# Two small transfers sent earlier on the sync engine's queue, in a fused attention and feed-forward kernel

## The chip, the cores and the metric

The kernel runs on one core of a Trainium2 chip. The metric is the device time of one execution in microseconds (us), the median of the runs shown.

## What is computed

The input `x` has 8 batches of 128 tokens and 512 channels. Cut to what matters here:

```
h  = x @ cond_weight[id_b].T                      # one of 8 matrices per batch
q, k, v = h @ wq.T, h @ wk.T, h @ wv.T            # 32 query heads, 8 key heads, 16 wide
q, k = rope(q), rope(k)
s  = q k^T / 4, causal mask                       # 128 x 128 per head and batch
x  = x + softmax(s) v @ wo.T
y  = x @ W.T + b + 2 * (x @ lora_A[id2_b]) @ lora_B[id2_b]
g, u = qlinear(y, gate), qlinear(y, up)           # 4-bit weights plus rank 32 terms
out = x + qlinear(silu(g) * u, down)
```

All sums are in float32; operands of the large matmuls are split into a high and a low part.

## The kernel before

The work is done in two halves (`for i in range(HALVES)`) of four batches each. Every engine has its own program, written out by hand, and the engines meet only at semaphores. SyncE (SP in the profile) does no arithmetic: its program is one list of DMA issues with waits between them. It runs through that list strictly in order, so a wait holds everything that is written behind it.

In the attention stage of a half, the softmax is computed from transposed scores. TensorE first multiplies plain scores (L956, L960), VectorE takes their maxima over the keys (`maxima`, L716), TensorE transposes the maxima of a batch (`turn_max`, L967), and VectorE writes their negative into the tile `shift` (`store_shift`, L727), which has two buffers, for even and odd batches. SyncE then copies the 32 rows of `shift` as two 8 KB DMAs into rows of the packed queries `q4`, in the arena (`load_shift(b)`, L316 to L322, the DMA at L320). The transposed scores (`scores_turned`, L983) multiply these rows with the packed keys, so the maximum is subtracted inside the matmul; ScalarE takes the exponential of their result (L488), GpSimd masks it (L626), and TensorE forms the weighted values (L996) and the row sums (L1006). The first transposed scores of a batch wait for its shift:

```
if s % 8 == 0:
    pe.wait_ge(s_srow[b % 2], 32 * (2 * i + b // 2 + 1))
```

TensorE runs ahead by one batch with the plain scores: the maxima of batch 1 are turned in the middle of batch 0's transposed scores, those of batch 2 in the middle of batch 1's. Between groups, dummy matmuls on a constant tile (`keep_warm`, L886) are placed by the table `WARM`.

Two other kinds of loads stand in SyncE's list beside the shift rows:

- `load_lora()` (L307 to L314): for each of the four batches, a value is read from `ids_sb` into registers (L310), and the batch's adapter matrices go to `loraA` (L311) and `loraB` (L313), 64 KB each. They are used after attention, in the matmuls L1083 and the copy L504.
- the resident weights of the feed-forward stage, in the first half only, in three rounds through a common staging region (L335 to L348). Round 0 is `gB` and `dB` (704 KB and 256 KB, L343). ScalarE copies it out with L404 and L405, behind its last attention copies (L495). `load_w2` (L324) and the rounds 1 and 2 come later.

Of the kernel before, what the change touches and what calls it, by code (L numbers as in the profile page):

```python
# [18 lines left out]
NB = B // HALVES  # L19
# [33 lines left out]
def adaln_attn_ffn(nc, xT, ids, cond_w, proj_w, wo_w, c2_w, c2_b, c2_A, c2_B, gu_q, dn_q, scales,  # L53
                   gA, uA, gB, uB, dA, dB, rope_tab, eye, key_rows, mask_q, mask_k, out):
    with ExitStack() as ctx:
# [89 lines left out]
        def f(ap):  # L145
            return ap.bitcast(F32)
# [116 lines left out]
        def _(sp):  # L263
# [10 lines left out]
            for i in range(HALVES):  # L274
# [32 lines left out]
                def load_lora():  # L307
                    sp.wait_ge(s_pack, (i + 1) * 16 * 3 * ROT)
                    for b in range(NB):
                        a = sp.value_load(ids_sb[0:1, B + i * NB + b:B + i * NB + b + 1], min_val=0, max_val=SLOTS - 1)  # L310
                        sp.dma_start(loraA[:, b, :, :].rearrange("p k r -> p (k r)"),  # L311
                                     c2_A[bass.ds(a, 1)].rearrange("a p n -> p (a n)")).then_inc(s_la, 16)
                        sp.dma_start(loraB[32 * b:32 * b + 32, :],  # L313
                                     c2_B[bass.ds(a, 1)].rearrange("a r n -> r (a n)")).then_inc(s_lb, 16)  # L314

                def load_shift(b):  # L316
                    sp.wait_ge(s_shift, i * NB + b + 1)
                    for r in range(2):
                        row = 64 * r + 3
                        sp.dma_start(f(q4[row:row + 1, :, :, S * b:S * b + S]),  # L320
                                     f(shift[4 * GROUPS * r:4 * GROUPS * r + 4 * GROUPS, b % 2, :])
                                     ).then_inc(s_srow[b % 2], 16)  # L322

                def load_w2():  # L324
                    sp.wait_ge(s_ST, (i + 1) * 8 * NB)
                    sp.dma_start(stage_flat[:, 0:2048], c2_w).then_inc(s_w2raw, 16)

                load_shift(0)
                load_lora()
                if i:  # L330
                    for b in range(1, NB):
                        load_shift(b)
                    load_w2()
                else:
                    for r, parts in enumerate([[(0, gB), (IP, dB)], [(0, uB), (IP, dA)], [(0, gA), (512, uA)]]):  # L335

                        sp.wait_ge(s_reshi, (1, 3, 7)[r])
                        if r:
                            sp.wait_ge(s_reslo, 2 * r)
                        else:  # L340
                            sp.wait_ge(s_wolo, 1)
                        for at, src in parts:
                            sp.dma_start(stage_flat[:, 2048 + at:2048 + at + src.shape[1]],  # L343
                                         src).then_inc(s_raw[r + 1], 16)
                        if r == 0:
                            for b in range(1, NB):
                                load_shift(b)
                            load_w2()  # L348
                    sp.wait_ge(s_reshi, 8)
                    sp.wait_ge(s_reslo, 5)  # L350
# [299 lines left out]
        def _(dve):  # L650
# [23 lines left out]
            for i in range(HALVES):  # L674
# [88 lines left out]
                def read_next(count):  # L763
                    for _, n in zip(range(count), todo):
                        read(n)
# [108 lines left out]
        def _(pe):  # L874
# [16 lines left out]
            for i in range(HALVES):  # L891
# [146 lines left out]
                def issue_next(count):  # L1038
                    for _, n in zip(range(count), todo):
                        issue(n)  # L1040
# [195 lines left out]
```

## Time and profile before

| | before |
|---|---|
| median of 3 runs | 402.8 us (400.79 to 403.09) |
| profiled execution | 405.43 us |
| its span, first to last instruction | 402.6 us |
| TensorE busy | 370.1 us (92%) |
| VectorE busy | 235.7 us (59%) |
| ScalarE busy | 157.5 us (39%) |
| GpSimd busy | 155.4 us (39%) |
| mean share of the DMA engines in use by SyncE's queue | 32.0% |
| mean granted TensorE clock | 0.961 of full |

The profile describes one execution. Its own time is 2.8 us above its span; the rest of the time lies outside the instructions. All times of day in the text are microseconds from the start of the span. TensorE is called busy while a matmul is in its pipeline, so its share says that it is seldom empty, not that it is at its peak.

### The profile page before, as it was taken

Reading aid. Unit: us, or ns where it says so; the run is one execution under the profiler, and the core shown is the slowest. Engines: PE = TensorE matmul, PEld = TensorE weight load, DVE = VectorE, ACT = ScalarE, POOL = GpSimd, SP = SyncE. Lnnn points to the kernel's source line nnn. Section 1 sums busy time; section 2 is a strip of 40 time slices with the busy share of each in tenths; the row PEclk is TensorE's granted clock in tenths of the full one; section 3 lists DMA queues with packets and bytes.
Section 4 is the critical chain, followed back from the end, with each engine's and each line's share of the span. In section 5 each row is a group of like instructions: output and inputs, shape, how many; then the busy total and the mean of one; then the engine's idle time right before and its main releaser. Section 6 shows DMA issues by size and latency. Waiting matters only on the chain.

```text
span 402.6 us, 5121 instructions
## 1 busy us (share of the span) xinstructions
PE 370.1 (92%) x1856; PEld 260.0 (65%) x1856; DVE 235.7 (59%) x361; ACT 157.5 (39%) x274; POOL 155.4 (39%) x154
## 2 busy tenths in 40 slices
PE   6999987889989999999999997988899999999893
PEld 2988432223777888887899853422287788888682
DVE  0068685844635579995422777583531548999315
ACT  1256144442633267673002322445331326676200
POOL 6035953566760013324033372457765001424200
PEclk9899989988989999999999998896999999999999
DMA  7953731003213634345084272000502043433002
GB/s 224 409 184 129 264 88 69 3 1 106 87 55 126 241 104 147 115 131 211 0 240 180 78 285 70 15 2 3 209 22 84 0 156 118 145 112 124 0 0 105
DMA packets 21130, 46.72 MB, mean 116 GB/s; under 512 B 2674, under 2 KB 8690, under 8 KB 19826
## 3 DMA queue, kind: packets, MB, share of 16 engines
q1 hardware_dynamic: 18514, 45.28, 32.0%
q10 hardware_dynamic: 2592, 1.13, 1.1%
q8 instruction: 14, 0.23, 0.2%
q14 instruction: 10, 0.08, 0.1%
HBM read 36.31 MB, written 2.10 MB: 95 GB/s over the span
## 4 chain that ended last, share of the span: by engine, by line
PE 72%; DVE 9%; DMA 5%; POOL 5%; issue 3%; ACT 2%; SPq 2%; ACTq 1%; DVEq 0%; POOLq 0%
PE bank L1118 10%; PE bank L1117 10%; PE bank L879 6%; PE bank L880 5%; PE bank L881 5%; PE bank L1147 4%; PE bank L1148 4%; PE bank L1006 4%; PE bank L910 4%; DVE nrm L736 3%; PE bank L996 3%; DMA bias<-in_c_b_dram 3%; PE bank L1122 2%; PE bank L886 2%; PE bank L956 2%
## 5 line engine op out<-in xcount | busy, mean ns | idle before, releaser
L1117 PE MATMUL bank<-arena,wf 128*128 128x512 f32 x176 | 68.5, 389 | 0.0
L1118 PE MATMUL bank<-arena,wf 128*128 128x512 f32 x176 | 68.5, 389 | 0.0
L626 POOL TENSOR_SCALAR_AFFINE_SELECT slots<-slots 128x512 f32<-128x512 f32 x64 | 38.8, 635 | 41.2 <-ACT slots L488 41.1
L488 ACT ACTIVATE slots<-bank 128x512 f32<-128x512 f32 x64 | 33.7, 603 | 47.1 <-PE bank L983 47.0
L716 DVE TENSOR_REDUCE mx<-bank 128x4 f32<-128x512 f32 x64 | 41.0, 682 | 17.2 <-PE bank L960 16.6
L517 ACT ACTIVATE wf<-stage 128x512 fp32r<-128x512 int32 x32 | 20.1, 634 | 57.7 <-PE bank L1122 40.4
L646 POOL TENSOR_TENSOR xc<-slots,xc 128x512 fp32r<-128x512 f32 x8 | 11.0, 1375 | 78.7 <-ACT xc L534 78.7
L736 DVE RECIPROCAL nrm<-bank 128x128 f32<-128x128 f32 x32 | 28.1, 916 | 21.5 <-PE bank L1006 21.5
L1118 PEld LDWEIGHTS bank<-arena,wf 128*128 128x128 f32 x176 | 33.0, 188 | 6.9
L1117 PEld LDWEIGHTS bank<-arena,wf 128*128 128x128 f32 x176 | 33.0, 188 | 6.9
L836 DVE SCALAR_TENSOR_TENSOR slots<-slots 128x512 f32<-128x512 f32 x22 | 32.7, 1485 | 0.8
L646 POOL TENSOR_TENSOR arena<-slots,arena 128x512 fp32r<-128x512 f32 x14 | 19.9, 1424 | 29.6 <-ACT arena L534 29.6
L825 DVE TENSOR_SCALAR wf<-stage 128x512 fp32r<-128x512 int32 x34 | 17.3, 517 | 20.8 <-PE bank L1148 13.6
L983 PE MATMUL bank<-arena,k 64*128 64x512 f32 x64 | 23.5, 526 | 4.3 <-ACT slots L488 2.9
L956 PE MATMUL bank<-maskr 64*128 64x512 f32 x64 | 22.2, 487 | 3.6 <-DVE mx L716 3.4
L983 PEld LDWEIGHTS bank<-arena,k 64*128 64x128 f32 x64 | 10.1, 207 | 23.0 <-ACT slots L488 10.3
L1147 PE MATMUL bank<-arena,wf 128*128 128x512 f32 x56 | 22.2, 397 | 2.8 <-DVE wf L825 2.8
L1006 PE MATMUL bank<-slots,ones 128*32 128x512 f32 x128 | 20.0, 701 | 2.3 <-DVE nrm L736 2.3
L1148 PE MATMUL bank<-arena,wf 128*128 128x512 f32 x56 | 21.8, 390 | 0.0
L996 PE MATMUL bank<-slots,vpad 128*32 128x512 f32 x128 | 20.0, 697 | 2.0 <-POOL slots L626 2.0
L886 PE MATMUL bank<-warm 128*128 128x512 bf16 x64 | 19.5, 442 | 1.1 <-DVE warm L651 1.1
L848 DVE SCALAR_TENSOR_TENSOR slots<-bank,slots 128x512 f32<-128x512 f32 x22 | 15.2, 692 | 7.3 <-ACT slots L542 7.3
(137 smaller groups left out, 774.2 us busy)
## 6 DMA issues: line engine op xcount, KB each, us to landing
stage<-in_gu_q_dram SPq DMA_DIRECT2D x22, 512.0 KB, 3.8
stage<-in_dn_q_dram SPq DMA_DIRECT2D x10, 512.0 KB, 3.2
raw<-in_cond_w_dram SPq DMA_DIRECT2D x4, 1024.0 KB, 8.4
arena<-arena SPq DMA_DIRECT2D x16, 256.0 KB, 2.5
stage<-in_cond_w_dram SPq DMA_DIRECT2D x3, 1024.0 KB, 7.6
arena<-slots SPq DMA_DIRECT2D x8, 256.0 KB, 2.4
stage<-in_c_w_dram SPq DMA_DIRECT2D x2, 1024.0 KB, 4.8
out_dram<-slots SPq DMA_DIRECT2D x8, 256.0 KB, 4.9
```

Source lines behind the costliest of these rows:

```text
L488: nc.scalar.activation(slots[:, n, :], bank[ST_BANK[(8 * b + n) % 3]][:, :], ACT.Exp, scale=QK_SCALE).then_inc(s_exp, 1)
L626: nc.gpsimd.affine_select(out=p, in_=p, compare_op=ALU.is_ge, fill=0.0, base=0, pattern=[[0, GROUPS], [1, S]], channel_multiplier=-1).then ...
L716: nc.vector.tensor_reduce(mx[:, b % 2, 4 * t:4 * t + 4, j], bank[at][:, :].rearrange("p (g k) -> p g k", g=4), AX_X, ALU.max).then_inc(s_m ...
L736: nc.vector.reciprocal(nrm[:, b % 2, S * j:S * j + S], bank[1][:, S * j:S * j + S]).then_inc(s_rec, 1)
L836: nc.vector.scalar_tensor_tensor(out=u, in0=th, scalar=0.5, in1=u, op0=ALU.mult, op1=ALU.mult).then_inc(s_h, 1)
L983: mm(ps[:, :], k4[rows, g % 4, tokens], q4[rows, g % 4, :, tokens], start=True, stop=True).then_inc(s_ST, 1)
L996: last = mm(bank[0][32 * m:32 * m + 32, :], vpad[:, b, 2 * m + c, :], slots[:, ST_ORDER.index(2 * m + c), :], start=(c == 0), stop=(c == 1 ...
L1006: last = mm(bank[1][32 * m:32 * m + 32, :], ones2[:, c, :], slots[:, ST_ORDER.index(2 * m + c), :], start=(c == 0), stop=(c == 1), tile_po ...
L1117: mm(ps[w][:, :], wt[:, w, k, :], xb[:, 0, k, :], start=(k == 0), stop=False)
L1118: mm(ps[w][:, :], wt[:, w, k, :], xb[:, 1, k, :], start=False, stop=(k == KB - 1))
L1147: mm(bank[4 + o][:, :], wt, hid(n, 0), start=(n == 0), stop=False)
L1148: last = mm(bank[4 + o][:, :], wt, hid(n, 1), start=False, stop=(n == I_TILES - 1))
```

## The change

The two DMAs of `load_shift(1)` move ahead of `load_lora()`, in both halves. Those of `load_shift(2)` move, in the first half, ahead of round 0 of the resident loads (`gB`, `dB`); in the second half they stay directly behind the LoRA loads. `load_shift(3)` stays where it was. No other engine's program changes.

```
                 load_shift(0)
+                load_shift(1)
                 load_lora()
+                load_shift(2)
                 if i:
-                    for b in range(1, NB):
-                        load_shift(b)
+                    load_shift(3)
                     load_w2()
                 else:
...
                         if r == 0:
-                            for b in range(1, NB):
-                                load_shift(b)
+                            load_shift(3)
                             load_w2()
```

On SyncE, in the first half, behind the shift rows of batch 0 (the first two rows; L310 and L311 are the first of the LoRA loads):

```order
 L320 DMA arena<-shift 1x16x128 [waits s_shift]
 L320 DMA arena<-shift 1x16x128
+L320 DMA arena<-shift 1x16x128 [waits s_shift]
+L320 DMA arena<-shift 1x16x128
 L310 TENSOR_LOAD ids_sb [waits s_pack]
 L310 ISA x2
```

Batch 1's pair now stands where the first LoRA load stood, and its wait for `s_shift` holds all eight LoRA loads. The second half has the same difference at this place.

On SyncE, in the first half, at the end of the LoRA loads (`in_gB_dram`, `in_dB_dram` are round 0 of the resident loads):

```order
 L311 DMA loraA<-in_c_A_dram 128x128
 L313 DMA loraB<-in_c_B_dram 32x512
-L343 DMA stage<-in_gB_dram 128x1408 [waits s_wolo,s_reshi]
-L343 DMA stage<-in_dB_dram 128x512
 L320 DMA arena<-shift 1x16x128 [waits s_shift]
 L320 DMA arena<-shift 1x16x128
-L320 DMA arena<-shift 1x16x128 [waits s_shift]
-L320 DMA arena<-shift 1x16x128
+L344 DMA stage<-in_gB_dram 128x1408 [waits s_wolo,s_reshi]
+L344 DMA stage<-in_dB_dram 128x512
 L320 DMA arena<-shift 1x16x128 [waits s_shift]
 L320 DMA arena<-shift 1x16x128
```

Before, round 0 stood directly behind the LoRA loads and ahead of batch 1's rows; now it stands behind the wait for batch 2's rows and ahead of batch 3's.

## Rows read from the trace of the kernel before

**Rows 1.** The page: the chain that ended last, by engine.

```profile
PE 72%; DVE 9%; DMA 5%; POOL 5%; issue 3%; ACT 2%; SPq 2%; ACTq 1%; DVEq 0%; POOLq 0%
```

**Rows 2.** Waits of all engines: total us, times, longest.

```profile
PEld bank L983 <- DMA arena<-shift: 2.2, 1, 2.2
```

**Rows 3.** Waits of SyncE's own queue, same columns.

```profile
SPq L320 <- DVE shift L727: 40.1, 7, 9.3
```

**Rows 4.** The chain that ended last, 59 to 64 us: start, us, what.

```profile
59.61 3.69 DMA arena<-shift
```

**Rows 5.** Timeline, first half: PE's weight loads, PE, DVE, ACT (start, us, what).

```profile
61.02 0.12 PEld L1006 LDWEIGHTS bank<-slots,ones 128*32 128x32 f32 x4 [0.33 <-issue]
63.34 0.18 PEld L983 LDWEIGHTS bank<-arena,k 64*128 64x128 f32 x2 [2.20 <-DMA arena<-shift]
...
63.34 0.50 PE L983 MATMUL bank<-arena,k 64*128 64x512 f32 x2 [1.29 <-DMA arena<-shift]
73.74 0.50 PE L983 MATMUL bank<-arena,k 64*128 64x512 f32 x2
96.28 2.33 PE L886 MATMUL bank<-warm 128*128 128x512 bf16 x10
...
56.71 0.28 DVE L727 TENSOR_SCALAR shift<-bank 32x128 fp32r<-32x128 f32 x1 [0.45 <-PE bank L967]
67.93 0.28 DVE L727 TENSOR_SCALAR shift<-bank 32x128 fp32r<-32x128 f32 x1 [0.99 <-PE bank L967]
...
101.51 1.37 ACT L404 ACTIVATE guB<-stage 128x1408 fp32r<-128x1408 f32 x1
```

**Rows 6.** Timeline, second half: the same places.

```profile
255.84 0.12 PEld L1006 LDWEIGHTS bank<-slots,ones 128*32 128x32 f32 x4 [0.31 <-issue]
256.80 0.19 PEld L983 LDWEIGHTS bank<-arena,k 64*128 64x128 f32 x2 [0.84 <-issue]
...
267.19 0.50 PE L983 MATMUL bank<-arena,k 64*128 64x512 f32 x2
...
261.38 0.28 DVE L727 TENSOR_SCALAR shift<-bank 32x128 fp32r<-32x128 f32 x1 [0.99 <-PE bank L967]
```

**Rows 7.** Timeline of SyncE's queue, first half.

```profile
49.97 1.24 SPq L320 DMA_DIRECT2D arena<-shift  x2
52.02 0.36 SPq L311 DMA_DIRECT2D loraA<-in_c_A_dram  x1
...
57.66 0.37 SPq L313 DMA_DIRECT2D loraB<-in_c_B_dram  x1
58.13 0.37 SPq L343 DMA_DIRECT2D stage<-in_gB_dram  x1
58.55 0.42 SPq L343 DMA_DIRECT2D stage<-in_dB_dram  x1
59.02 1.18 SPq L320 DMA_DIRECT2D arena<-shift  x2
```

**Rows 8.** Timeline of SyncE's queue, second half.

```profile
245.26 0.37 SPq L311 DMA_DIRECT2D loraA<-in_c_A_dram  x1
...
250.97 0.38 SPq L313 DMA_DIRECT2D loraB<-in_c_B_dram  x1
251.86 0.55 SPq L320 DMA_DIRECT2D arena<-shift  x1
```

**Rows 9.** Line L320, all 16 issues: landing times min, median, max.

```profile
DMA to landing us min/median/max: 1.8/1.8/3.8
```

**Rows 10.** DMA issues of the page: KB each, us to landing.

```profile
stage<-in_gB_dram SPq DMA_DIRECT2D x1, 704.0 KB, 4.0
stage<-in_dB_dram SPq DMA_DIRECT2D x1, 256.0 KB, 4.4
```

**Rows 11.** Stretches: busy us by engine, then granted clock, DMA share, GB/s.

```profile
core 0: us, PE busy (x) PEld busy (x) DVE busy (x) ACT busy (x) POOL busy (x), PEclk, DMA share, GB/s
57.40:60.60 3.20, 3.20 (x17) 1.13 (x18) 2.56 (x4) 1.88 (x4) 2.39 (x4) 0.50 0.59 174
61.98:63.34 1.36, 0.07 (x4) 0.00 (x0) 0.00 (x0) 0.00 (x0) 0.00 (x0) 1.00 0.20 68
63.34:96.28 32.94, 28.27 (x163) 9.05 (x163) 18.04 (x26) 15.62 (x30) 21.67 (x30) 0.90 0.11 34
256.80:289.01 32.21, 27.53 (x166) 8.37 (x162) 18.03 (x26) 15.72 (x30) 21.19 (x30) 0.89 0.11 39
```

## The prediction

> **What bounds the kernel now.** I read the chain that ended last first: 72% of it is TensorE, 5% DMA [rows 1]. So a change on SyncE's queue can only be worth what TensorE now waits for a transfer. The table of waits gives all of that for the moved DMAs: TensorE's weight load for the transposed scores L983 waited for the shift rows once, for 2.2 us [rows 2]. SyncE's own waits say which batch it was. There are eight pairs of shift rows, and for seven of them SyncE stood waiting for VectorE [rows 3]: the rows went out as soon as they existed. The eighth is batch 1 of the first half. VectorE had written it at 56.71 + 0.28 = 56.99 [rows 5], but SyncE was still in the LoRA loads and round 0 of the resident loads, and issued it only at 59.02 and 59.61 [rows 4, 7]. The second DMA of the pair then took 3.69 us to land, and this piece stands in the chain that ended last [rows 4]. TensorE resumed at 63.34, when it had landed.
>
> The second half runs the same program and is the control. There the LoRA loads are out at 250.97 + 0.38 = 251.35, before VectorE has written batch 1's rows, and SyncE issues them at 251.86 [rows 8]. TensorE's L983 starts at 256.80 without a wait for a DMA [rows 6]. The second half shows what the first should look like without the stall, and that this half has nothing to gain.
>
> **The change, part by part.** *The stall that goes.* The reader should compare two gaps. From the last weight load of the sums L1006 to that of L983 it is 256.80 - 255.84 = 0.96 us in the second half [rows 6], of which 0.84 is put down to issue. In the first half it is 63.34 - 61.02 = 2.32 us [rows 5]. Taken away is 2.32 - 0.96 = **1.36 us**, so L983 would start at 61.98. The matmul row itself shows 1.29 us of idle time before L983 [rows 5]. These are the two bounds if the stall goes whole; I take 1.36, since the weight load is what is issued first. The 2.2 us of the wait table is no gain, because 0.84 of it stands in the second half too.
>
> *Does it go whole?* SyncE will stand at the wait for batch 1 when VectorE writes it. In the second half the issue came 0.03 us after VectorE's end [rows 6, 8], with the rows written at about 251.83. So the pair goes out at 57.02 and 57.61 and occupies the queue until 57.02 + 1.18 = 58.20 [rows 7]. All 16 landings of such a row lie between 1.8 and 3.8 us, with 1.8 as the median [rows 9]. Landed at 57.61 + 1.8 = 59.4, it is 2.6 us ahead of TensorE; at the worst 3.8, 61.4, it is still 0.6 us ahead. The landing of 3.69 us came right behind `gB` and `dB`, 960 KB that themselves took 4.0 and 4.4 us [rows 7, 10]. With them behind it, I take 1.8.
>
> That row can be set beside the Trainium skill, page "DMA: Bandwidth & Descriptors", section "Queues, rings and completion order": on each DMA engine the descriptors of a queue row are consumed in ring order. By that rule the 960 KB was in front of the 8 KB, and the landing should fall back to the quick kind; without the rule the landing could stay at 3.8 us. The stall goes in both cases.
>
> *What is late next?* Between 61.98 and 63.34 ScalarE, GpSimd and VectorE were all idle, and the clock was granted in full [rows 11]. Nothing but the shift rows was on its way to TensorE. After L983 the halves run alike: from batch 1's first transposed scores to batch 2's it is 73.74 - 63.34 = 10.40 us and 267.19 - 256.80 = 10.39 us [rows 5, 6], although in the second half there was no stall before it. So a start without a stall does not run into a later limit, and the 1.36 us is kept.
>
> *The LoRA loads, both halves.* They move behind the wait for batch 1, eight DMAs and four reads of an id. From the end of batch 0's pair to the first LoRA issue it is 52.02 - 51.21 = 0.81 us, and the train lasts 58.03 - 52.02 = 6.01 us [rows 7]; in the second half it lasts 251.35 - 245.26 = 6.09 us [rows 8]. First half: 58.20 + 0.81 + 6.01 = 65.02. Batch 2's rows exist at 68.21 - 1.36 = 66.85 [rows 5], so SyncE is free 1.8 us before it is wanted. Second half: 251.86 + 1.18 + 0.81 + 6.09 = 259.94 against 261.66 [rows 6], 1.7 us. A further 3 us of cover lies behind: batch 2's rows, issued at 66.9 and 67.5, land at 69.3, and TensorE wants them at 73.74 - 1.36 = 72.38. The LoRA data itself is used after attention. Cost: nothing.
>
> *Round 0, first half.* `gB` and `dB` move from 58.13 to behind batch 2's pair, about 68.1. They land by some 73.0 by their own landings [rows 10]. ScalarE reads them with L404 at 101.51 [rows 5], then 100.15: 27 us of cover. Behind them on SyncE stands batch 3's pair, which is ready one batch, some 10.4 us, after batch 2's; two issues of 0.37 and 0.42 us [rows 7] do not hold it. Cost: nothing.
>
> Here a rule speaks against the change: the same page of the Trainium skill, section "Rules for kernel authors", advises to issue a DMA early and wait for it late, and this edit issues ten of them later in the first half and eight in the second. By the rule the setup of those loads would be exposed; by the trace 27 us of cover is left for round 0, so the sum keeps zero.
>
> *Batch 2's rows.* Moving them ahead of round 0 keeps that round from delaying them. Without it SyncE would have been free in time as well. Nothing.
>
> **The sum.** Span 402.6 - 1.36 = 401.24; profiled execution 405.43 - 1.36 = 404.07; on the median, 402.8 - 1.36 = **401.4 us**. The profiled execution was 2.6 us above the median, so its places in time may differ a little from those of a median run. The runs before spread over 2.3 us, more than the gain: a difference below 1% is not told from no change here.
>
> **Rivals.**
>
> *The clock moves (403.0 or 399.8).* The granted clock halves, to 1.2 GHz, in stretches of some 3 us within attention; 57.40 to 60.60 is one, with TensorE busy throughout [rows 11]. Everything after 61.98 now comes 1.36 us sooner, and may meet such stretches at other places. If all the work in one is TensorE's, one more or one fewer costs or returns at most half its length: 3.20 / 2 = 1.6 us. That the effect exists is shown by the halves themselves: from the same start to the warm-up matmuls they take 32.94 and 32.21 us, with 0.90 and 0.89 of the clock [rows 11], a difference of 0.73 us for the same instructions. The first figure carries one more stretch under TensorE: 401.4 + 1.6 = 403.0. The second carries one fewer: 399.8. Against either of them: the low stretches also fall where TensorE partly waits, so most shifts are worth less than the bound.
>
> The page "TensorE: Matmul & The Clock Gate" of the Trainium skill, section "What's actually happening", adds that the gate's window runs free of the kernel's start, so that the same kernel can count different numbers of slow matmuls from run to run. By that rule one profile cannot say which way the places fall, and the two figures are about equally likely.
>
> *The LoRA train becomes the new wait (slower).* It now lies between the pairs of batches 1 and 2. It decides from a delay above 1.8 + 3.1 = 4.9 us in the first half and 1.7 + 3.1 = 4.8 us in the second; each microsecond beyond is paid one for one at batch 2's transposed scores. If each train took twice as long, 12 us, it would cost 6.0 - 4.9 = 1.1 and 6.1 - 4.8 = 1.3 us, and the time would be 402.8 - 1.36 + 2.4 = 403.8, slower than before. For it: the train has never been seen in this neighbourhood, beside the exponentials and masks. Against it: it took 6.01 us with the resident data of the first half about and 6.09 us without it.
>
> *Nothing happens (402.8).* The stall could be peculiar to the profiled execution: in a median run SyncE might be through before TensorE gets there. Against it: the lag is made by the queue's order, 2.0 us from the rows' being written to their issue, and both ends follow from earlier work of the same half.
>
> **How the numbers follow.** The forecast, 401.4 with small shifts of the clock, has 0.64. One more low stretch (403.0) has 0.12, one fewer (399.8) 0.12; the LoRA train 0.03; nothing 0.06; other causes 0.03. The range from 399.6 to 403.4 takes in the forecast, no effect and both cases of the clock; outside lie the LoRA train and pairs of clock stretches. Faster by more than 1%, below 398.8, would take the gain and two stretches fewer: 0.04. Slower by more than 1%, above 406.8, would take three mishaps: 0.02. The rest, 0.94, is within 1%.
>
> **What would show it.** In the changed kernel's profile, TensorE's L983 no longer waits for the shift rows; its weight load in the first half comes 0.96 us after the last one of L1006. SyncE waits for VectorE in all eight pairs, batch 1's pair is issued within 0.1 us of L727's end, and all 16 landings are near 1.8 us. The LoRA train ends near 65 and 260 us. The prediction is wrong if L983 waits for another engine from about 62 us on, if batch 2's L983 waits for shift rows, or if batch 1's stretch to batch 2 exceeds 10.4 us at full clock.

## The result and the profile after

| | before | changed |
|---|---|---|
| median, first measurement, 20 runs each | 402.46 us | 400.0 us |
| lowest to highest | 398.25 to 407.17 us | 394.86 to 408.51 us |
| median with all later runs | 402.21 us (154 runs) | 400.27 us (44 runs) |
| mean with all later runs | 402.16 us | 400.55 us |
| profiled execution: span, mean granted clock | 402.6 us, 0.961 | 399.3 us, 0.963 |

The ratio of the first measurement is 0.9898, 95% interval 0.9866 to 0.993. Over all runs the means differ by 1.6 us, give or take 0.95 us at 95%, and the medians by 1.9 us (0.9 to 2.9). The forecast was 1.4 us, a ratio of 0.9966. The time lies in the range, but the ratio of 0.9898 stands for a gain of 4.1 us, clearly above the forecast; the medians of the same runs differ by 2.5 us and their means by 2.0 us, give or take 1.8 us. The given ratios leave out the slower runs of each kernel, which weighs heavily where the runs of one kernel scatter by several microseconds, so I read medians and means of all runs beside them.

The chain of the changed kernel has less DMA and almost no queue time, where before it had 5% and 2% [rows 1]:

```profile
PE 79%; DVE 11%; POOL 3%; issue 2%; ACT 2%; DMA 2%; SPq 0%; DVEq 0%; ACTq 0%
```

In SyncE's waits the shift rows now have eight waits for VectorE, where it was seven [rows 3]; in the table of all engines nobody waits for them any more, where it was 2.2 us [rows 2]:

```profile
SPq L320 <- DVE shift L727: 38.8, 8, 9.2
```

SyncE's queue, timeline, answers to rows 7 and 8:

```profile
50.30 8.19 SPq L320 DMA_DIRECT2D arena<-shift  x4
...
64.95 0.37 SPq L313 DMA_DIRECT2D loraB<-in_c_B_dram  x1
66.08 1.18 SPq L320 DMA_DIRECT2D arena<-shift  x2
...
255.22 0.38 SPq L313 DMA_DIRECT2D loraB<-in_c_B_dram  x1
258.88 11.53 SPq L320 DMA_DIRECT2D arena<-shift  x4
```

The first row covers the pairs of batches 0 and 1, 50.30 to 58.49. The LoRA train follows and ends at 65.32, and at 255.60 in the second half, before the rows of batch 2 exist. All landings of line L320, min, median, max, where the longest was 3.8 [rows 9]:

```profile
DMA to landing us min/median/max: 1.8/1.8/1.9
```

TensorE's weight loads before and at batch 1's L983, both halves:

```profile
60.22 0.13 PEld L1006 LDWEIGHTS bank<-slots,ones 128*32 128x32 f32 x4 [0.30 <-issue]
61.19 0.19 PEld L983 LDWEIGHTS bank<-arena,k 64*128 64x128 f32 x2 [0.84 <-issue]
...
252.20 0.20 PEld L1006 LDWEIGHTS bank<-slots,ones 128*32 128x32 f32 x4 [0.66 <-issue]
253.99 0.19 PEld L983 LDWEIGHTS bank<-arena,k 64*128 64x128 f32 x2 [1.59 <-issue]
```

In the first half the gap is 0.97 us, as it should be without a wait. In the second it is 1.79 us, and not a wait: the clock was low there, and the matmuls of L1006 take longer. So 0.96 us is the gap without a wait at full clock alone; at half clock it is up to 1.8 us. The granted clock is the third value from the end of each row:

```profile
57.40:60.60 3.20, 3.12 (x24) 1.20 (x24) 2.58 (x4) 2.07 (x4) 2.40 (x4) 1.00 0.09 23
...
49.69:61.19 11.50, 9.52 (x54) 4.06 (x54) 8.95 (x16) 4.13 (x8) 6.09 (x9) 1.00 0.09 25
61.19:93.36 32.17, 27.57 (x166) 8.44 (x163) 18.03 (x26) 15.73 (x30) 20.94 (x30) 0.89 0.23 78
238.14:253.99 15.85, 13.88 (x54) 5.53 (x54) 8.95 (x16) 4.24 (x8) 4.85 (x8) 0.68 0.07 20
```

The second and the fourth row are the same 54 matmuls, from batch 0's turned maxima (L967) to batch 1's first transposed scores, and neither holds a wait for a transfer: 11.50 us at full clock, 15.85 us at 0.68 of it. The first half of the kernel before took 63.34 - 49.36 = 13.98 us for it, with the low stretch of 57.40 to 60.60 [rows 11] and the stall. The row of before that starts it:

```profile
49.36 0.27 PE L967 MATMUL bank<-eyef,mx 128*32 128x128 f32 x1 [0.78 <-DVE mx L716]
```

So of 2.48 us gained here, 1.36 is the stall as forecast. The rest, 1.12, I put down to the low stretch that the changed kernel's profile doesn't have there. The remainder of the 3.3 us between the spans lies where neither profile waits for shift rows: 0.8 us less from there to the warm-up matmuls (32.17 us at a clock of 0.89 against 32.94 at 0.90 [rows 11]), 1.6 us less from there to the second half's first L967, 1.7 us more from that to batch 1's L983, 0.4 us less behind it, 0.3 us more ahead of 49. I read these as scatter, with the 1.7 us made by the clock of 0.68; the others are not traced further. One pair of profiles can't say what the change is worth; it shows that the stall is gone.

### The profile page after: what moved, and what is told of

It is laid out like the page before. It is cut to its first block, busy times and chain, and to the rows that moved or that the text cites. A ratio compares the mean times of both kernels' runs of the same rounds, so it can differ in the third digit from the quotient of the medians.

```text
span 399.3 us, 5121 instructions
## 1 busy us (share of the span) xinstructions
PE 367.8 (92%) x1856; PEld 259.3 (65%) x1856; DVE 236.1 (59%) x361; ACT 157.3 (39%) x274; POOL 155.6 (39%) x154
## 4 chain that ended last, share of the span: by engine, by line
PE 79%; DVE 11%; POOL 3%; issue 2%; ACT 2%; DMA 2%; SPq 0%; DVEq 0%; ACTq 0%
PE bank L1117 10%; PE bank L1118 10%; PE bank L910 6%; PE bank L879 6%; PE bank L881 5%; PE bank L880 5%; DVE nrm L736 5%; PE bank L1006 4%; PE bank L1147 4%; PE bank L1148 4%; DVE mx L716 3%; PE bank L996 3%; PE bank L956 3%; PE bank L886 3%; PE bank L1122 2%
## 5 line engine op out<-in xcount | busy, mean ns | idle before, releaser
L983 PE MATMUL bank<-arena,k 64*128 64x512 f32 x64 | 23.3, 515 | 3.1 <-ACT slots L488 2.9
L983 PEld LDWEIGHTS bank<-arena,k 64*128 64x128 f32 x64 | 9.6, 200 | 21.6 <-issue 10.2
L1006 PE MATMUL bank<-slots,ones 128*32 128x512 f32 x128 | 20.0, 698 | 2.3 <-DVE nrm L736 2.3
```

Source lines behind the costliest of these rows:

```text
L983: mm(ps[:, :], k4[rows, g % 4, tokens], q4[rows, g % 4, :, tokens], start=True, stop=True).then_inc(s_ST, 1)
L1006: last = mm(bank[1][32 * m:32 * m + 32, :], ones2[:, c, :], slots[:, ST_ORDER.index(2 * m + c), :], start=(c == 0), stop=(c == 1), tile_po ...
```

## The experiments

Each line gives medians: the kernel, and the kernel before in the same call (29 to 35 runs). All experiments have 12 runs but e5, which has 6.

| | what | median us | before |
|---|---|---|---|
| e1, e16 | the changed kernel again | 401.3, 400.27 | 402.21, 402.47 |
| e2 | move in the first half only | 401.44 | 402.21 |
| e3 | before, stall filled with dummies | 403.18 | 402.21 |
| e4 | before, shift rows issued later still | 403.1 | 402.21 |
| e5, e9 | before, warmed | 402.96, 402.51 | 402.19, 401.84 |
| e6, e10 | changed, warmed | 396.45, 397.26 | 402.19, 401.84 |
| e7 | move in the second half only | 402.55 | 402.19 |
| e8 | round 0 behind batch 1's rows, LoRA ahead | 401.34 | 402.19 |
| e11 | changed, warmed, batch 1's rows only | 398.12 | 401.84 |
| e12 | changed, warmed further | 396.4 | 401.84 |
| e13 | before, cold | 401.77 | 402.47 |
| e14 | changed, cold | 401.68 | 402.47 |
| e15 | changed, warmed, first half only | 398.87 | 402.47 |

### The change again, and by halves

> The changed kernel once more, beside the kernel before on the same chip. Theory A (only the stall): about 1.4 us faster, ratio near 0.9966; the rest of the 2.5 us between the medians is the scatter of the granted clock. Theory B (the stall also costs clock, because TensorE's idle time brings low stretches): 2.5 us or more faster, ratio 0.994 or below, and a mean granted clock that is higher than in the runs of the kernel before.

Ratio 0.9945 (0.9898 to 0.9993), 0.9 us between the medians: this is theory A's figure, within a wide interval, and does not exclude B. The mean clock was 0.967 in the one and 0.966 in the other, against theory B.

e2 keeps the move in the first half alone:

```
                 load_shift(0)
-                load_shift(1)
+                if not i:
+                    load_shift(1)
                 load_lora()
+                if i:
+                    load_shift(1)
                 load_shift(2)
```

> The move in the first half alone. Both theories: all of the gain is here, within 0.5 us of the changed kernel run beside it; L983 waits for no shift row. If the second half took part in the gain, this kernel would be slower than the changed one by that part.

By its median it is as good as e1, within a scatter of 2 us and more. Its profile brought what I had excluded, a wait in the second half (there the program is in the order of before). Timeline of PE's weight loads, of VectorE and of SyncE, second half (lines are shifted by 3), and the stretch with its clock:

```profile
249.46 0.13 PEld L1009 LDWEIGHTS bank<-slots,ones 128*32 128x32 f32 x4 [0.30 <-issue]
251.56 0.19 PEld L986 LDWEIGHTS bank<-arena,k 64*128 64x128 f32 x2 [1.97 <-DMA arena<-shift]
...
246.29 0.28 DVE L730 TENSOR_SCALAR shift<-bank 32x128 fp32r<-32x128 f32 x1 [0.46 <-PE bank L970]
...
247.42 0.38 SPq L313 DMA_DIRECT2D loraB<-in_c_B_dram  x1
247.85 9.73 SPq L320 DMA_DIRECT2D arena<-shift  x4
...
240.00:251.50 11.50, 8.54 (x49) 3.51 (x48) 8.56 (x15) 4.13 (x8) 4.79 (x8) 1.00 0.18 51
```

At full clock VectorE wrote batch 1's rows at 246.57, while SyncE was still in the LoRA train; they went out 1.28 us late, directly behind the LoRA train, landed after 2.2 and 3.1 us, and TensorE lost 2.10 - 0.96 = 1.14 us. In the profile of before the clock had been low from 245 to 248, ahead of this place:

```profile
245.00:248.20 3.20, 3.20 (x11) 1.59 (x11) 1.84 (x4) 0.54 (x2) 0.00 (x0) 0.50 0.15 46
```

That made the rows late and TensorE later still, so that the train was through first. Hence **theory C**: the transfer's time does not depend on TensorE's clock, TensorE's arrival does, so the stall is larger the higher the clock, and it exists in both halves. That the transfer's time doesn't depend on it is an assumption here; it is taken up again behind e15.

e7 moves only the second half's rows:

```
                 load_shift(0)
+                if i:
+                    load_shift(1)
                 load_lora()
                 if i:
-                    for b in range(1, NB):
+                    for b in range(2, NB):
                         load_shift(b)
```

> The move in the second half alone. Theory A: nothing, equal to the kernel before within 0.3 us. Theory C: no wait for shift rows in the second half, and faster by a part of 1.1 to 1.6 us, about 0.8 on average over the clock's states.

Its profile has no wait for shift rows in the second half (one of 1.2 us in the first, of which 1.30 - 0.96 = 0.3 us is lost), but the time shows nothing: 402.55 against 402.19 us, with a scatter of 2.2 us in 12 runs. It excludes neither 0 nor 0.8 us and decides nothing by time.

### What the stall is made of

e3 fills it with dummies, e4 was to double it:

```
 # e3
                 for b in range(NB):
+                    if i == 0 and b == 1:
+                        pe.wait_ge(s_exp, i * 32 + 6)
+                        keep_warm(6, ST_BANK[8 % 3])
                     pair(b, 0)
 # e4
                         if r == 0:
+                            for _ in range(3):
+                                sp.value_load(ids_sb[0:1, 0:1], min_val=0, max_val=ADAPTERS - 1)
                             for b in range(1, NB):
```

> The kernel before with six dummy matmuls (about 1.3 us at full clock) put where TensorE waits for batch 1's shift rows in the first half; the late transfer stays. Theory A: within 0.3 us of the kernel before, since the stall is only filled. Theory B: faster by the clock's part, about 1.1 us, since TensorE is no longer idle there, while L983 still starts when the rows land.

> The kernel before with three more reads of an id (0.45 us each in the chain) on SyncE ahead of batch 1's shift rows in the first half, so that they go out about 1.4 us later and the stall doubles to 2.7 us. Theory A: 1.4 us slower than the kernel before. Theory B: clearly more, 2.5 us or above, with a lower mean clock.

Filling brought nothing: 403.18 us, 1 us above before by the median and 0.3 us by the mean, both within the scatter. In its profile the dummies end inside the stall and 0.84 us of TensorE's waiting for the rows is left: without them the gap would hold a stall of 2.3 us (L1006's last weight load at 59.19, L983's at 62.47). The second half, not filled, has a stall of its own, 2.55 - 0.96 = 1.6 us. So this does not show theory B; it leaves open what a filled stall in both halves would do.

e4 did not do what it was made for. Its reads pushed the issue to 60.51, 1.5 us later than before [rows 7], yet the rows landed at the same time, since they now took only 2.2 us. SyncE's timeline, the landings of this pair, and TensorE's weight loads:

```profile
60.51 8.95 SPq L320 DMA_DIRECT2D arena<-shift  x4
...
DMA to landing us min/median/max: 1.9/2.1/2.2
...
61.77 0.20 PEld L1008 LDWEIGHTS bank<-slots,ones 128*32 128x32 f32 x4 [0.66 <-issue]
63.42 0.19 PEld L985 LDWEIGHTS bank<-arena,k 64*128 64x128 f32 x2 [1.46 <-DMA arena<-shift]
```

Second DMA out at about 61.1, landed at 63.3, 63.30 in the kernel before [rows 4]. So the landing didn't follow the issue; it is as late as in the kernel before, behind the same 960 KB. Nor did TensorE stand idle: its clock was low from 56 to 63.5, its matmuls L1006 lasted until L983 began, and the gap of 1.65 us is that of e8 at the same clock, where nobody waits. Rows that landed 6.4 us after they were written cost nothing here, because TensorE was as late. As a test of a doubled stall e4 says nothing; it says what fixes both ends of the stall.

e8 takes only these 960 KB away from ahead of the rows, and leaves the LoRA loads:

```
                 else:
+                    load_shift(1)
                     for r, parts in enumerate(...):
...
                         if r == 0:
-                            for b in range(1, NB):
+                            for b in range(2, NB):
                                 load_shift(b)
```

> In the first half round 0 of the resident loads (960 KB) goes behind batch 1's shift rows, the LoRA loads stay ahead of them; the second half as before. If the landing behind the 960 KB makes the stall, it goes: issue at about 58.1, landed by 60.6, before TensorE at full or low clock is more than 0.5 us there, and the first half is as good as in the changed kernel when the clock is low. If the issue itself, behind the LoRA loads, is what counts, 0.5 to 1 us of stall is left.

```profile
58.76 0.37 SPq L313 DMA_DIRECT2D loraB<-in_c_B_dram  x1
59.19 1.18 SPq L320 DMA_DIRECT2D arena<-shift  x2
...
DMA to landing us min/median/max: 1.8/1.8/1.8
```

The landing of the same pair behind the LoRA train alone, at once after it, is 1.8 us. Written at 58.14, the rows have landed at 61.6, 3.4 us later, where it was 6.3 us in the kernel before: in the first half the resident data made most of the lateness. That nobody waits for shift rows in this profile proves nothing by itself, since its clock was low at the place and TensorE came 6.6 us after the writing; at full clock it comes after 3.9 us (below), which would still be in time. The time can't tell: the median is 0.85 us below before and the mean 0.3 us above it.

### The clock fixed from both sides

Theory C was put to a test by changing TensorE's clock around the rows in both kernels. The warmed kernels fill idle time ahead of the turned maxima; the cold ones lose dummies that are there:

```
 # warmed (e5, e9 from before; e6, e10 from changed)
+                keep_warm(3, 5)
                 for n in range(8, FIRST):
                     issue(n)
...
+                    if b == 0:
+                        keep_warm(5, 1)
                     issue_next(1)
                     pair(b, 2)
 # cold (e13 from before, e14 from changed)
-WARM = (12, 2, 2, 3, 4, 10)
+WARM = (12, 2, 2, 0, 0, 10)
```

> The kernel before with dummy matmuls where TensorE idles ahead of the first two turned maxima of each half (three in 0.78 us, five in 1.25 us), so that its clock stays full around batch 1's shift rows. Theory C (the late rows cost more the sooner TensorE arrives: 1.4 us when a low stretch slows it, about 2.3 us in the first half and 1.1 to 1.6 us in the second at full clock): L983 waits for the rows in both halves, 3.4 to 3.9 us together; what the clock gives back is lost at these waits, and the kernel is within 1 us of the kernel before. Theory A (one stall of 1.4 us): one wait of 1.4 us, none in the second half.

> The same dummy matmuls in the changed kernel. Theory C: no wait for shift rows, and 3.4 to 3.9 us faster than the warmed kernel before of this call. Theory A: 1.4 us faster than that one. Either way it should be no slower than the changed kernel, and faster by the clock.

> The warmed kernel before again, beside the warmed changed kernel on one chip. Two stalls of 1.7 to 2.0 us, 3.7 us together, plus what the clock falls for TensorE standing idle there: 5 to 6.5 us slower than the warmed changed kernel if both hold (theories B and C), 3.7 us if the clock has no part (C alone), 1.4 us by theory A.

> The warmed changed kernel again: 396.5 us as in its first run, within 1 us, no wait for shift rows.

Warmed, the change is worth 402.96 - 396.45 = 6.5 us and 402.51 - 397.26 = 5.3 us (by the means 7.0 and 5.1 us, give or take 1.1 and 1.5 us). Warmed, the kernel before gains nothing that its runs show. e5, PE's weight loads in both halves:

```profile
59.56 0.13 PEld L1006 LDWEIGHTS bank<-slots,ones 128*32 128x32 f32 x4 [0.30 <-issue]
62.54 0.19 PEld L983 LDWEIGHTS bank<-arena,k 64*128 64x128 f32 x2 [2.85 <-DMA arena<-shift]
...
252.80 0.13 PEld L1006 LDWEIGHTS bank<-slots,ones 128*32 128x32 f32 x4 [0.30 <-issue]
255.47 0.19 PEld L983 LDWEIGHTS bank<-arena,k 64*128 64x128 f32 x2 [2.54 <-DMA arena<-shift]
```

The stalls are 2.98 - 0.96 = 2.02 and 2.67 - 0.96 = 1.71 us, 3.7 us in all; in e9 2.5 and 1.3 us. e6 at the same places (in e10 the gaps are 0.97 us too; its second pair took 2.6 us to land, and TensorE's wait for it cost nothing):

```profile
60.58 0.13 PEld L1006 LDWEIGHTS bank<-slots,ones 128*32 128x32 f32 x4 [0.30 <-issue]
61.55 0.19 PEld L983 LDWEIGHTS bank<-arena,k 64*128 64x128 f32 x2 [0.84 <-issue]
...
250.35 0.13 PEld L1006 LDWEIGHTS bank<-slots,ones 128*32 128x32 f32 x4 [0.30 <-issue]
251.31 0.19 PEld L983 LDWEIGHTS bank<-arena,k 64*128 64x128 f32 x2 [0.84 <-issue]
```

The difference in time is more than 3.7 us. Part of it is the clock right behind the first half's stall. The stretch after it in e5, and the same in e6:

```profile
63.50:66.50 3.00, 3.00 (x15) 1.18 (x17) 2.58 (x4) 1.65 (x4) 2.40 (x4) 0.54 0.00 0
```

```profile
63.50:66.50 3.00, 3.00 (x24) 1.04 (x24) 2.00 (x5) 1.25 (x3) 1.65 (x3) 1.00 0.27 82
```

In this stretch e5 runs fifteen matmuls and e6 twenty-four. e9 shows the same order: TensorE idle within 60.20 to 63.60, then half clock in most of the next stretch; in e10 neither.

```profile
60.20:63.60 3.40, 0.99 (x12) 0.08 (x4) 0.24 (x1) 0.00 (x0) 0.27 (x1) 1.00 0.63 239
64.40:67.40 3.00, 2.94 (x16) 0.90 (x18) 2.57 (x4) 1.85 (x4) 2.40 (x4) 0.69 0.00 0
```

```profile
60.20:63.60 3.40, 3.34 (x24) 1.44 (x24) 2.23 (x4) 2.06 (x4) 2.03 (x4) 1.00 0.25 66
64.40:67.40 3.00, 2.13 (x14) 0.95 (x10) 2.45 (x5) 2.12 (x5) 1.36 (x3) 1.00 0.18 49
```

Its price in the first half: from the writing of batch 1's rows to batch 2's first L983, e5 takes 74.26 - 56.66 = 17.60 us and e6 71.95 - 57.67 = 14.28 us; 3.32 less the stall of 2.02 is 1.30 us. With it 2.02 + 1.30 + 1.71 = 5.0 us is found, of 5.3 us between the two spans. In e9 and e10 the same reading gives 18.41 - 14.26 = 4.15 us, less 2.53: 1.6 us for the clock, and 2.5 + 1.6 + 1.3 = 5.4 us of 6.7 between the spans; the rest is not traced. So theory B's price is seen behind the two longest stalls, and only there. Behind the second half's stall of 1.71 us in e5 the clock stays full until 282, 26 us later; most of that stretch:

```profile
255.50:275.00 19.50, 16.50 (x106) 5.65 (x106) 14.64 (x22) 9.86 (x19) 12.10 (x18) 1.00 0.01 3
```

Nor does a low stretch follow within 17 us the stalls of 0.9 to 1.6 us in the second halves of e2, e3, e9 and e15. Two cases against these agree with a price for long stalls and don't prove it: low stretches come elsewhere too, as in e6 near 88 and 109 us, where no shift rows are waited for. The Trainium skill, page "TensorE: Matmul & The Clock Gate", section "HAM oscillation — how this bites in real kernels", has the same order of events, a transfer wait, then a colder restart; the traces of e5 and e9 agree, and the profile of before, whose 1.36 us of idling was not followed by a low stretch, and the 1.71 us of e5's second half show that not every wait does it.

> The kernel before without the seven kinds of dummies around the first scores (WARM[3] and WARM[4] zero, 13 dummies fewer in each half), so that TensorE idles more and its clock is low more often as batch 1's rows are due. Theory C: TensorE comes later or just in time in most runs, so the waits for shift rows are shorter than 1.4 us or gone in one of the halves.

> The changed kernel without the same dummies. Theory C: 0 to 2 us faster than the cold kernel before of this call, clearly less than the 5 to 6 us of the warmed pair. Theory A: 1.4 us. If the difference is again 4 us or more, the clock around the rows is not what decides.

Cold, the change is worth 401.77 - 401.68 = 0.1 us; by the means 0.1 us too, give or take 1.1 us. e13's weight loads in both halves, and its clock in the first:

```profile
62.75 0.20 PEld L1006 LDWEIGHTS bank<-slots,ones 128*32 128x32 f32 x4 [0.66 <-issue]
64.30 0.18 PEld L983 LDWEIGHTS bank<-arena,k 64*128 64x128 f32 x2 [1.36 <-DMA arena<-shift]
...
255.29 0.12 PEld L1006 LDWEIGHTS bank<-slots,ones 128*32 128x32 f32 x4 [0.46 <-issue]
256.25 0.19 PEld L983 LDWEIGHTS bank<-arena,k 64*128 64x128 f32 x2 [0.84 <-issue]
...
49.00:56.00 7.00, 6.63 (x22) 3.51 (x21) 4.99 (x11) 2.18 (x4) 3.54 (x5) 0.50 0.18 45
```

The clock is at half from 49 to 56 and stays so until 64. At that clock the gap of 1.55 us holds hardly a stall: it is 1.37 us at the same place in e14, where nobody waits, so at most 0.2 us is lost, and the second half loses nothing. The rows still landed as late as before, 3.6 us after they were issued; TensorE was late with them.

The three pairs together, with the kernels' mean clocks in the runs of before and changed: cold 0.950 and 0.948, gain 0.1 us; as given 0.968 and 0.968, gain 1.6 us by the means; warmed 0.975 and 0.980, gain 5.1 to 7.0 us by the means. **This ordering was forecast by theory C.** Theory A has 1.4 us in all three, and theory B as put down before the runs gave no ordering.

> The warmed changed kernel with the move taken back in the second half. Theory C: one wait for shift rows of 1.5 to 2 us, in the second half, and 2 to 3 us slower than the warmed changed kernel (396.5 to 397.3 us in its two runs), so about 399. Theory A, nothing to gain in the second half: 397.

The diff is e2's, on the warmed kernel. Its second half:

```profile
249.81 0.13 PEld L1009 LDWEIGHTS bank<-slots,ones 128*32 128x32 f32 x4 [0.30 <-issue]
251.64 0.19 PEld L986 LDWEIGHTS bank<-arena,k 64*128 64x128 f32 x2 [1.70 <-DMA arena<-shift]
```

One wait, 1.83 - 0.96 = 0.87 us, less than expected; the time is 398.87 us, 1.6 to 2.4 us above the two warmed changed runs, though in another call. The second half has a share, at full clock: the time says so across two calls, the profile by the wait itself.

Theory C is half right about the second half. Nine profiles have its order of before. In four (before, e4, e8, e13) nobody waits, in five (e2, e3, e5, e9, e15) TensorE does, and the landings of batch 1's pair differ too. First the pair of the kernel before, issued 251.86, then e5's, issued 251.00:

```profile
DMA to landing us min/median/max: 1.8/1.8/1.8
...
DMA to landing us min/median/max: 1.8/2.8/3.8
```

In all five with a stall the second DMA of the pair took 3.1 to 3.8 us, in all four without one 1.8 us. Had it taken 1.8 us in the five, it would have landed 0.2 to 0.5 us before TensorE came. So the second half's stall needs two things: rows that go out late, behind the train, and a slow landing. In the same five, and in none of the four, a transfer of another queue, which the profile calls "instruction", begins between the issue and the usual landing. e5, 251.0 to 253.4:

```profile
q8 instruction: 1, 0.02, 3.5%
```

It is one packet of 16 KB of 1.4 us; in the kernel before the next one begins at 255.16, behind the landing. No run moves this packet, so that it is what slows the DMA is likely and not shown. The first half is theory C's plain case: in all seven profiles of its old order the rows landed 5.2 to 6.4 us after they were written, and in six of them each DMA took 3.6 to 3.8 us, at full clock (e3, e5, e9) and at half (e13) alike; in e4, issued later, it was 1.9 and 2.2 us.

> The changed kernel a third time. Theory C: a mean 1.5 to 2.5 us below the kernel before beside it, with a wider scatter; theory A: 1.4 us.

2.2 us below the kernel before beside it, by the means too (400.18 and 402.40 us). Its own scatter was small, a standard deviation of 1.3 us against 2.5, where the changed kernel had 3.7 in the first measurement and 2.8 in e1: the wider scatter that was expected did not come.

### Which part of the change counts, and a better kernel

e11 leaves batch 2's rows behind round 0, as before:

```
                 load_lora()
-                load_shift(2)
                 if i:
+                    load_shift(2)
                     load_shift(3)
...
                         if r == 0:
+                            load_shift(2)
                             load_shift(3)
```

> The warmed changed kernel with only batch 1's rows moved; batch 2's rows stand behind round 0 of the resident loads again (first half). SyncE is through both loads at about 66 us, before those rows exist, but they may land behind the 960 KB: landing up to 3.8 us after an issue at 66 to 67, which is before TensorE wants them at about 72. Equal to the warmed changed kernel within 0.5 us by every theory.

```profile
65.76 1.18 SPq L320 DMA_DIRECT2D arena<-shift  x2
...
DMA to landing us min/median/max: 3.6/3.7/3.7
...
71.02 0.19 PEld L984 LDWEIGHTS bank<-arena,k 64*128 64x128 f32 x2 [0.84 <-issue]
```

Batch 2's rows do land late, after 3.7 us, at 70.0, and TensorE wants them at 71.0. Nobody waits. Medians 398.12 and 397.26 us, means 397.66 and 397.27: no difference clear of the scatter. Moving batch 2's rows is an insurance of 1 us, and no gain is seen.

e12 adds dummies to the last batch and ahead of the product behind the residual:

```
+                    if b == NB - 1:
+                        keep_warm(1, 2)      # ahead of pair(b, 1)
...
+                        if b == NB - 1:
+                            keep_warm(2, 2)  # ahead of values(b - 1, 1)
...
+                    if b == NB - 1:
+                        keep_warm(2, 2)      # ahead of values(b, 0)
...
+                keep_warm(7, 3)
                 for k in range(KB):
                     pe.wait_ge(s_w2lo, i * KB + k + 1)
```

> The warmed changed kernel with more dummy matmuls: five in the last batch's transposed scores and seven ahead of the residual stage's first product, where TensorE idles 0.5 to 1.9 us at a time. If the clock is what is left, the two low stretches near 88 and 109 us of its profile go and up to 1.5 us each is gained, 394 to 395 us; if the dummies delay work instead, it is up to 1 us slower.

396.4 us, 0.9 us below e10 on the same chip, at a mean clock of 0.986 against 0.980; below a microsecond this can't be told. e6, e10 and e12 are the fastest and beat both kernels: 4.6 to 5.7 us faster than the kernel before of their calls.

## Why the prediction was wrong, point by point

*The place and the stall of the profile: right.* It was the one late pair, worth 1.36 us at the clock of that execution; with the move TensorE's gap fell to 0.97 us, the issue came 0.02 us after VectorE's end (57.35 and 57.33), and no landing in that profile was above 1.9 us (2.6 us in e10 and e16, at no cost).

*"The second half ... is the control ... this half has nothing to gain": this step failed.* It had a low stretch ahead of the place, which shifted VectorE's rows and TensorE behind the LoRA train. At full clock the same program stalls 1.1 us (e2), 1.6 (e3), 1.7 (e5), 1.3 (e9) and 0.9 us (e15), each time with one slow landing in the pair. The rows of before could have warned: between the pair of batch 0 and batch 1's rows lay 56.99 - 49.97 = 7.0 us in the first half, where SyncE needs 1.2 + 0.8 + 6.1 = 8.1 us for that pair and the train [rows 7, 8]. In the second half of before there were 251.83 - 243.26 = 8.6 us for it, because the clock was low in between. With the clock as given, two profiles of this half have the stall (e2, e3) and three don't (before, e4, e8): it was one draw and no control.

*"These are the two bounds if the stall goes whole": mis-sized.* 1.29 and 1.36 were two readings of one execution. Working from when the rows are written: TensorE arrives 61.19 - 57.33 = 3.9 us later at full clock, 4.99 with the low stretch of before, 6.6 us in the changed kernel's second half with its clock low nearly all along. With the rows behind both loads, L983 starts on them 6.3 us (before), 5.9 us (e5) and 6.4 us (e9) after it. The stall in the first half is the difference, so 2.0 to 2.5 us at full clock and nothing at the lowest (e4). With the clock as given, the first half's stall was 1.4 us (before), 2.3 (e3, by the gap), 0 (e4) and 0.3 us (e7), 1.0 in the mean, and the second half's 0, 1.1, 1.6, 0 and 0 (before, e2, e3, e4, e8), 0.5 in the mean. From these few profiles I estimate 1.5 us for the whole change. It is near the forecast of 1.4 and the 1.6 us of the means, but is made up otherwise: that the one profile's 1.36 us came so close to the average is in part luck. I had listed the stretch 57.40 to 60.60 as a price of the clock rival and not asked what the stall would be without it.

*The clock rival: right in that it scatters the times, wrong in how.* I let it move the result up or down independently of the stall. It changes the stall's worth, and behind the two longest stalls at full clock stood a low stretch, 1.3 us (e5, e6) and 1.6 us (e9, e10).

*What was costed at nothing: right.* The LoRA train ended at 65.32 and 255.60 (65.02 and 259.94 forecast, the latter against a second half that ran 4 us earlier), batch 2's pair went out when written, and round 0 was out by 68.4, 30 us ahead of ScalarE's L404 at 98.60. That batch 2's rows gain nothing was confirmed by e11. The slower rival, the train as the new wait, did not happen in any profile.

*Still open.* How far the first measurement's ratio of 0.9898 is chance: by the runs together the gain is 1.6 us by the means and 1.9 by the medians, at most 2.9, and the forecast of 1.4 is inside that interval. So what is shown is that the gain is not one number but runs from about 0 to 5 us and more with the clock; that its average as given is above 1.4 us is not shown. Open too are what makes the slow landing in the second half and whether the low stretch behind a long stall is brought by it. e7 did not measure the second half's share as given.

## What to carry to other kernels

When a small transfer gates TensorE, work out its worth as arrival of the data minus arrival of TensorE, and take TensorE's arrival at full clock as well as at the profile's; a stretch of half clock ahead of a wait hides the wait. When you subtract a gap without a wait, take it at the same clock. A second instance of the same code is no control until its clock is the same, and its landings too. In the first half here a small transfer's landing was fixed by what stood ahead of it in the queue: order the queue by when data is wanted, and try warming and reordering together, since here warming alone was worth nothing and both together 5 us.

## What the runs showed of the hardware that was not expected

- Two 8 KB transfers behind 960 KB landed 3.7 us after issue; issued 1.5 us later they landed at the same moment, after 2.2 us (e4); behind eight LoRA loads they took 1.8 us (e8, and the second halves of before, e4 and e13), but one of the two took 3.1 to 3.8 us in the five second halves (e2, e3, e5, e9, e15) where a 16 KB packet of the instruction queue began before the usual landing.
- The same 54 matmuls and the work between them took 11.50 us at a granted clock of 1.00 and 15.85 us at 0.68, without any wait for a transfer.
- A stall of 2 to 2.5 us at full clock was followed by a stretch at half clock in both warmed runs of the kernel before, and stalls of 0.9 to 1.7 us (before; second halves of e2, e3, e5, e9 and e15) were not, within 17 us.
